# The values are turned and the states cleared before the inverse's last step instead of behind it

**Profile.** One profiled execution on the slowest core, in us unless ns is written; L12 is line 12 of the kernel. 1 busy time (PEld: TensorE's weight loads), 2 busy tenths in 40 slices (PEclk: granted clock), 3 DMA queues, 4 the chain that ended last, 5 costly groups with the idle time before them and its releaser, 6 DMA issues.

```text
span 1003.0 us, 43171 instructions
## 1 busy us (share of the span) xinstructions
PE 867.2 (86%) x19304; PEld 608.3 (61%) x19376; DVE 719.6 (72%) x1811; ACT 602.7 (60%) x1071; POOL 302.4 (30%) x380
## 2 busy tenths in 40 slices
PE   2685898899989999899989999999989999887964
PEld 1353575566666666666666665666666666655752
DVE  1557486778779777878779777878779776875352
ACT  5664576476946586476946587476946587243322
POOL 1040014242334223342334223342334223242141
PEclk9788999999999999999999999999999999978996
DMA  3134031331144021431144021431144021430100
GB/s 107 43 87 116 14 86 47 85 89 34 55 109 120 14 86 41 121 81 35 54 106 123 14 80 40 121 87 34 55 103 125 14 58 41 121 87 13 34 25 21
DMA packets 116937, 68.38 MB, mean 68 GB/s; under 512 B 71952, under 2 KB 97808, under 8 KB 116752
## 3 DMA queue, kind: packets, MB, share of 16 engines
q1 hardware_dynamic: 116752, 65.62, 24.1%
HBM read 52.49 MB, written 13.11 MB: 65 GB/s over the span
## 4 chain that ended last, share of the span: by engine, by line
PE 51%; DVE 20%; ACT 14%; issue 7%; DMA 4%; POOL 1%; SPq 1%; POOLq 0%; ACTq 0%; DVEq 0%
PE ps L1307 19%; PE ps L1326 18%; PE ps L1467 7%; DVE conv L926 3%; DVE raw L1206 3%; DVE raw L1207 3%; ACT raw L828 2%; DMA rl<-scratch_a_dram 2%; PE ps L1526 2%; PE ps L1313 2%; ACT conv L648 2%; DMA scratch_a_dram<-raw 2%; DVE vtok L1123 2%; PE ps L1361 2%; DVE hid L1136 1%
## 5 line engine op out<-in xcount | busy, mean ns | idle before, releaser
L1467 PEld LDWEIGHTS ps<-wdown,hid 128*128 128x128 f32 x1152 | 154.7, 203 | 51.8 <-issue 35.6
L1467 PE MATMUL ps<-wdown,hid 128*128 128x128 f32 x1152 | 165.8, 291 | 8.7 <-DVE hid L1136 8.0
L1307 PE MATMUL ps<-xnT,wup 128*128 128x512 f32 x288 | 161.9, 645 | 9.6 <-ACT raw L838 5.5
L926 DVE SCALAR_TENSOR_TENSOR conv<-raw,vecs,conv 128x1024 f32<-128x1024 f32 x96 | 123.9, 1291 | 14.5 <-ACT conv L648 12.2
L552 POOL TENSOR_TENSOR og<-og,ogate 128x128 f32<-128x128 f32 x128 | 92.1, 741 | 138.4 <-DVE og L1167 128.9
L814 ACT ACTIVATE delta<-ps 128x256 f32<-128x256 f32 x64 | 24.3, 380 | 179.7 <-PE ps L1326 179.7
L522 POOL TENSOR_TENSOR omr<-oms,small 128x4 f32<-128x4 f32 x64 | 24.3, 379 | 349.7 <-DVE oms L1160 349.7
L1307 PE MATMUL ps<-hn,wproj 128*128 128x512 f32 x192 | 103.5, 658 | 6.4 <-DVE hn L1057 3.2
L1136 DVE TENSOR_TENSOR hid<-hid,gates 128x512 f32<-128x512 f32 x128 | 91.2, 719 | 20.5 <-ACT hid L801 19.5
L801 ACT ACTIVATE hid<-ps 128x512 f32<-128x512 f32 x144 | 80.9, 597 | 29.2 <-PE ps L1307 28.9
L523 POOL TENSOR_TENSOR orr<-omr,small 128x4 f32<-128x4 f32 x64 | 74.1, 1158 | 5.0
(11 more groups left out here) (153 smaller groups left out, 1803.8 us busy)
## 6 DMA issues: line engine op xcount, KB each, us to landing
gates<-scratch_gate_dram SPq DMA_DIRECT2D x256, 128.0 KB, 3.1
xin<-in_x_dram SPq DMA_DIRECT2D x8, 512.0 KB, 4.7
xres<-in_x_dram SPq DMA_DIRECT2D x8, 512.0 KB, 4.7
scratch_a_dram<-raw SPq DMA_DIRECT2D x8, 512.0 KB, 2.8
rl<-scratch_a_dram SPq DMA_DIRECT2D x32, 128.0 KB, 3.6
scratch_t_dram<-raw SPq DMA_DIRECT2D x8, 512.0 KB, 2.7
rl<-scratch_t_dram SPq DMA_DIRECT2D x32, 128.0 KB, 3.9
out_dram<-xres SPq DMA_DIRECT2D x8, 512.0 KB, 3.8
```

Source lines behind the costliest of these rows:

```text
L926: ins = dve.scalar_tensor_tensor(out=cv, in0=raw[b4][:, :, i:i + T], scalar=w, in1=cv, op0=ALU.mult, op1=ALU.add)
L1307: pe.matmul(bank(g, *job), lhs, rhs, start=True, stop=True).then_inc(filled(g, *job), 1)
L1467: ins = pe.matmul(ps[:, BANK_Y, t * P:(t + 1) * P], h[:, t * P:(t + 1) * P], wdown[:, m, :], start=(m == 0 and t == 0), stop=(m == BLKS - ...
```

**Starting point.**

- time, median of 3 runs: 1008.54 us (1006.9 to 1016.45)
- profiled execution: its own time, its span: 1004.91 us, 1003.0 us
- TensorE matmul busy: 867.2 us (86%)
- VectorE busy: 719.6 us (72%)
- ScalarE busy: 602.7 us (60%)
- GpSimd busy: 302.4 us (30%)
- share of the chain of waits that ended last: TensorE 51%, VectorE 20%, ScalarE 14%
- of it the turns of the values, line 1123: 2%
- mean granted TensorE clock: 0.948

**Computes.**

```python
xn = layernorm(x)
x  = x + attn(xn) + ffn(xn)
# attn(x): h = rmsnorm(layernorm(x) * ln1_g + ln1_b) * rms_w
q, k, v = silu(causal_conv4(h @ Wq)), silu(causal_conv4(h @ Wk)), silu(causal_conv4(h @ Wv))
q, k = l2norm(q) * 32 ** -0.5, l2norm(k)            # 4 heads: 32 key, 64 value features
g, beta = -exp(A_log) * softplus(h @ Wa + dt_bias), sigmoid(h @ Wb)
for t in range(256):                                # S: 32x64 for each sequence and head
    S     = S * exp(g[t])
    delta = (v[t] - k[t] @ S) * beta[t]
    S     = S + outer(k[t], delta)
    o[t]  = q[t] @ S
x1  = x + (rmsnorm(o, o_norm_w) * silu(h @ Wg)) @ Wo
return gelu((layernorm(x1) * ln2_g + ln2_b) @ W2 + b2) + x1
# ffn(x): 2 shared and 16 routed experts 128 -> 64 -> 128 with gelu, the 4 likeliest routed
# experts weighted with their softmax probability
```

**Patch.** In each round the turns of the values, the copy of the last decays and the clearing of the states stand in VectorE's list ahead of `product(r, 17)` and `take_inverse`, directly behind the scaled keys. `product(r, 17)` does no work in any round: the step at that place is a shared block, which has no gates. A semaphore is added, raised by the copy and waited for on VectorE ahead of the first chunk.

```diff
@@ build, signals @@
         pt_ready = Signal("pt_ready", 1)
+        vtok_ready = Signal("values_in_columns_ready", 1)
@@ to_columns @@
                     dve.wait_ge(act_ready.sem, act_ready.at(g, 3 + v2))
                     dve.transpose(vtok[:, :, v2 * 32:v2 * 32 + 32], chunks(conv[:, 2 + v2, :]))
                 dve.wait_ge(*copied(g, "fromstart", 1))
-                dve.tensor_copy(egend[:], fromst[:, :, C - 1])
+                dve.tensor_copy(egend[:], fromst[:, :, C - 1]).then_inc(vtok_ready.sem, 1)
@@ chunk_first @@
             def chunk_first(p, c, link):
+                if c == 0:
+                    dve.wait_ge(vtok_ready.sem, vtok_ready.at(p, 1))
                 dve.wait_ge(ks_full.sem, ks_full.at(p, c + 1))
@@ round_ @@
                 if g is not None:
                     scale(p, g)
+                    dve.memset(state[:], 0.0).then_inc(s_ready.sem, 1)
+                    to_columns(g)
                 product(r, 17)
                 if g is not None:
                     take_inverse(g, link_a)
-                    to_columns(g)
-                    dve.memset(state[:], 0.0).then_inc(s_ready.sem, 1)
```

**Forecast.** TensorE waits behind VectorE's work at eight group ends; with that work moved into idle time, TensorE itself is the limit there. 6.5 full places x 1.5 us = 9.8 us less: 998.5 us, range 994.5 to 1005.

**Effect.** Faster: a run takes 1.2% less time than it did.

The changed kernel takes 995.85 us (median of four runs, 993.45 to 999.12) where the kernel before takes 1007.72 us (four runs beside it, 1003.6 to 1016.45): a ratio of 0.9884 with a 95% interval of 0.9842 to 0.9926, or 11.9 us less, with 7.5 to 15.9 us inside the interval. The forecast was 998.5 us, inside 994.5 to 1005.

A forecast was written before the change was run, and what follows sets the result against it.

The forecast's parts named there:

- VectorE's idle time would take the work: At eight group ends, turns, copy and clearing move into VectorE's 6.05 us idle time before the inverse's last step.
- The delay of the inverse's step: Turns wait for ScalarE's activations, ending at 336.90, so the inverse's last step begins 0.35 us later than 338.10.
- TensorE would be the limit of the place: At each group end, hn awaits TensorE's gate matmuls until 341.74; TensorE then limits, giving 1.5 us, not 2.3.
- The count of 6.5 full places: Eight group ends, the first gaining less and the last a little less, count as 6.5: 6.5 x 1.5 = 9.8 us.
- nearly all of it would stay: What follows each group end runs earlier, so nearly all of the 9.8 us should remain in the kernel's time.
- The way to the other side: Turns waiting for ScalarE delay the inverse's step and ttb, TensorE by 1 us per group: about 1015 us; slower chance 0.05.

**Why the prediction was right.**

The measured ratio, 0.9884, is a gain of 1.2%. The prediction had given a gain of over 1% a chance of 0.45 and a change within 1% one of 0.50, so the outcome fell into the slightly less likely of the two; the interval of 0.9842 to 0.9926 holds both.

**The main cause.** The kernel became 11.9 us faster because the turns of the values no longer stand between the inverse's last step and the first resid (the values of a group's first chunk minus what the state gives for its keys, which TensorE needs for its next product). They run in time in which VectorE had waited for TensorE, and TensorE loses the waits that they caused, 1.16 us for the cleared state and 0.39 us for resid in each of six groups. With only the turns moved, the kernel took 986.19 us (ratio 0.9817, 0.9743 to 0.9891); with only the clearing moved it took 1005.51 us (0.9989, 0.9951 to 1.0027), beside 1006.59 us for the kernel before on the same chip.

**That VectorE's idle time would take the work** was right. The idle time of 6.05 us ahead of the inverse's step became 3.59 us ahead of the turns, which start as soon as ScalarE has activated the first half of the values. The delay of the inverse's step, put at 0.35 us, was a little smaller. Before, the step began 0.78 us after the start of TensorE's last set of merging matmuls (337.32 and 338.10 us), after the change 0.95 us (338.05 and 339.00 us): 0.17 us of delay here, 0.14 to 0.24 us in the second to the seventh group. Behind the first group it cost nothing that can be measured: even with the turns left out in seven groups (7 x 2.4 us less work on VectorE; the values of the first group in their place) the kernel took 993.58 us, and 992.87 us with them.

**That TensorE would be the limit of the place, so that 1.5 us come of the 2.3 us that VectorE gains,** was right. hn waits 0.47 us for the gate matmuls, and TensorE's next work, the two products with the state, the up-projection and the product with resid, stands back to back. From the start of the second output projection to the first product with resid TensorE needed 7.47 us before and 5.78 us after. That is 1.69 us, 0.14 us more than the two idle times of 1.16 and 0.39 us that the rows of before show.

**Which of the two waits was worth something** was not asked in the prediction, and is what the experiments add. The longer wait, 1.16 us for the cleared state, was worth almost nothing by itself: with the clearing moved alone it vanished, but the wait for resid grew from 0.39 to 1.04 us, a new wait of 0.28 us for an emptied bank came in between, and the stretch of 7.47 us shrank to 7.25 us only. Both waits had one cause, the 2.36 us of turns in front of everything else on VectorE, and they end one after the other in the same list. Taking the 0.27 us of clearing away gives 0.22 us.

**The count of 6.5 full places.** The prediction counted the eight places as 6.5 full ones of 1.5 us each, 9.8 us; that was of the right size and a little low. Six places gave 1.69 us each and the last 1.22 us (there is no next group, so resid doesn't stand behind hn). At the first, TensorE's gate matmuls wait for the inverse's step, 0.81 us before and 1.55 us after, but the 0.38 us wait for the cleared state behind them is gone. The prediction let the first place gain less: it lost 0.36 us in this execution and gained 0.37 us in a second one of the same kernel (0.82 us of wait). The sum is 6 x 1.69 + 1.22 - 0.36 = 11.0 us, or 11.7 us with the second execution's first place, and 11.9 us (7.5 to 15.9) were measured. That the sum and the median agree so well is in part luck, since the interval is 8 us wide.

**That nearly all of it would stay** agrees with the times, and one pair of profiles doesn't show it: their spans differ by 5.7 us only. Before the first product with resid the changed kernel's profiled execution had already lost 2.66 us, at a granted clock of 0.82 against 0.89. Another profiled execution of the same changed kernel spanned 990.9 us. Whole rounds, from one second output projection to the next, show it where the clock was equal: at a granted clock of 0.98 a round took 112.24 to 113.16 us before (five rounds) and 110.83 and 111.63 us after (110.79 us in the other execution). The six rounds from the second place to the last took 684.0 us before and 679.5 and 678.2 us after, only 4.6 and 5.9 us less where the six places in them gave 10.1 us; three of them had a clock of 0.97 in either execution of the changed kernel and none before. With only the turns moved the same six rounds took 673.5 us, 10.5 us less. Whether the change has a part in the lower clock is not shown. Only the repeated runs show the size of the gain.

**The way to the other side.** The prediction's strongest way to a slower kernel was that the turns wait for ScalarE and hold the inverse's step back, so that TensorE is a microsecond late in each group. That happened in small at the first place alone, and not in every execution: TensorE's gate matmuls waited 1.55 and 0.82 us there in two executions of the changed kernel and 1.93 us with only the turns moved (1.65 us with the turns left out behind the first group), against 0.81 us before. In the first group ScalarE's activations came later against the merging matmuls; the turns could begin only at 112.41 us, while the last merging matmuls began at 113.58 us. At the other seven places of the profiled execution the stretch took 5.78 us each time.

**What to carry to other kernels.**

Work that is needed soon but is ready early belongs in the idle time ahead of a wait, not behind it. Before moving it, look at what its inputs wait for (here ScalarE's activations, done 1.2 us before the inverse's last step in the third round, but later against it in the first), and at what the waiting engine will be doing next, since that bounds the gain. When the same list ends several waits of one engine, the longest one named in the profile need not be the one worth removing: find the last item that the other engine needs, and count what stands ahead of it. Measure such a gain on a fixed stretch, from one instruction to another, and on repeated runs; the spans of two single executions differed here by half of the gain.

**What was not expected of the hardware.**

The first multiplication of the state by its decay, 128x256 on VectorE, takes 0.42 us in most chunks, but about 2.46 us in the first chunk of the second to the seventh group, where GpSimd adds up an output at the same time, in both kernels. These are the rows of the changed kernel's timelines of VectorE and, below, GpSimd:

```profile
344.08 2.46 DVE L1154 TENSOR_TENSOR sdec<-state,egend 128x256 f32<-128x256 f32 x1
```

```profile
343.91 2.35 POOL L578 TENSOR_TENSOR xres<-raw,xres 128x1024 f32<-128x1024 f32 x1 [13.36 <-DVE hn L1058]
```

GpSimd's addition is released by hn and starts 0.17 us ahead of VectorE's multiplication, and the short one lasts until 346.54 us, just past the end of the other at 346.26 us. In the first chunk of the first group, where GpSimd has no such addition, it takes 0.42 us. The Trainium skill's page "SBUF — State Buffer", section "SBUF: two separate sides", says that VectorE with two SBUF inputs and a GpSimd operation that reads SBUF exclude each other for the length of a whole instruction, whichever comes first. The trace agrees, with 2.46 us beside 2.35 us. No run here takes the addition away, but in the last group the two start further apart, and that shows the same. Again VectorE and GpSimd of the changed kernel:

```profile
912.16 1.22 DVE L1154 TENSOR_TENSOR sdec<-state,egend 128x256 f32<-128x256 f32 x1
```

```profile
910.75 2.35 POOL L578 TENSOR_TENSOR xres<-raw,xres 128x1024 f32<-128x1024 f32 x1 [18.27 <-DVE raw L1177]
```

Here the multiplication starts 1.41 us behind the addition and takes 1.22 us. In a second execution it starts 2.16 us behind it and takes 0.47 us; with only the clearing moved 1.23 and 1.40 us, with only the turns moved 1.20 and 1.43 us. In all of them, and in the third round, it ends 0.28 us after the addition. So it costs VectorE what is left of the addition, and it shows as busy time and not as idle time. TensorE does not wait for it in the third round: the decayed state is needed only when the products with delta are done, which TensorE begins at 350.80 us.

Single executions of one kernel lie as far apart as the change moves the median. The 13 runs of the kernel before on one chip go from 998.26 us at a mean granted clock of 0.957 to 1012.58 us at 0.934, though the clock is not all of it: another run at 0.934 took 1007.05 us. At the first place the same 32 products of the state took 0.65 us in the profiled execution of the kernel before and 1.08 us in that of the changed one; at the other seven places they took 0.65 us in both. At the first place they took 1.08 us in all four profiled executions with the turns ahead of the inverse's step, and 0.65 us in both with the turns behind it. Whether the change has a part in that is not shown; with these slower matmuls and the waits, the stretch from the last merging matmuls to the first product with resid took 8.70 us there, and 7.32 us before.
